# Cross attention of a decoder layer: the order of work on every engine laid out anew

**Trace summary.** The page is one execution under the profiler, slowest core; times in us unless marked ns, Lnnn a source line. Parts: engine busy times, 40 slices in busy tenths (PEclk is TensorE's granted clock), DMA queues, the critical chain, the costliest instruction groups (busy, mean ns, idle before and its releaser), DMA issues.

```text
span 1294.7 us, 26602 instructions
## 1 busy us (share of the span) xinstructions
PE 1109.1 (86%) x8525; PEld 921.0 (71%) x8525; DVE 847.6 (65%) x2149; ACT 679.1 (52%) x1435; POOL 636.6 (49%) x829
## 2 busy tenths in 40 slices
PE   7999975699878978897897988789799888899997
PEld 6888764577656756775665767567576766799997
DVE  7999974476558657665764766576476668465555
ACT  6999982355445535544553554455355554332222
POOL 5666771545555455545545554554555454511011
PEclk9999996999989999998999999899999999899999
DMA  2000101222112212222121222212112121200000
GB/s 82 7 11 6 31 2 43 77 50 62 44 44 50 62 42 50 52 54 49 44 62 42 50 53 53 50 46 61 41 42 56 48 53 38 86 6 7 8 10 9
DMA packets 47939, 54.38 MB, mean 42 GB/s; under 512 B 9152, under 2 KB 38848, under 8 KB 47680
## 3 DMA queue, kind: packets, MB, share of 16 engines
q1 hardware_dynamic: 47392, 52.50, 16.2%
q10 hardware_dynamic: 416, 0.20, 0.1%
HBM read 9.57 MB, written 1.05 MB: 8 GB/s over the span
## 4 chain that ended last, share of the span: by engine, by line
PE 49%; DVE 19%; POOL 14%; issue 11%; ACT 6%; DMA 1%; DVEq 0%; POOLq 0%; SPq 0%; ACTq 0%
PE ps L1214 8%; DVE xlow L1065 6%; PE ps L1203 5%; POOL xhalves L939 5%; PE ps L1648 4%; PE ps L1204 4%; PE ps L1180 4%; DVE xq_low L1052 4%; PE ps L1221 3%; ACT probs L517 3%; POOL xtotals L943 2%; PE ps L1629 2%; PE ps L1630 2%; PE ps L1631 2%; DVE xrsum_t L1075 2%
## 5 line engine op out<-in xcount | busy, mean ns | idle before, releaser
L1065 DVE TENSOR_REDUCE xlow<-ps 128x1 f32<-128x768 f32 x256 | 240.3, 953 | 275.4 <-PE ps L1180 275.2
L935 POOL TENSOR_TENSOR xhalves<-xprobs 128x1024 f32<-128x1024 f32 x64 | 151.8, 2372 | 196.3 <-ACT xprobs L995 195.8
L995 ACT ACTIVATE xprobs<-ps 128x1024 f32<-128x1024 f32 x192 | 193.7, 1026 | 101.7 <-PE ps L1204 100.6
L1203 PE MATMUL ps<-xq_both,xkeys 128*128 128x256 f32 x768 | 202.4, 298 | 27.3 <-DVE xlow L1065 26.9
L939 POOL TENSOR_TENSOR xhalves<-xhalves,xprobs 128x1024 f32<-128x1024 f32 x64 | 151.7, 2370 | 108.5 <-ACT xprobs L995 107.2
L1204 PE MATMUL ps<-xq_low,xkeys 128*128 128x256 f32 x768 | 194.4, 287 | 0.0
L1203 PEld LDWEIGHTS ps<-xq_both,xkeys 128*128 128x128 f32 x768 | 150.5, 196 | 44.0 <-DVE xlow L1065 39.5
L1214 PE MATMUL ps<-xprobs,xvals 128*64 128x256 f32 x1536 | 179.9, 383 | 1.3 <-ACT xprobs L995 1.3
L1204 PEld LDWEIGHTS ps<-xq_low,xkeys 128*128 128x128 f32 x768 | 150.6, 196 | 0.0
L1046 DVE TENSOR_TENSOR xkeys<-ps,xkeys 64x768 fp32r<-64x768 f32 x128 | 122.2, 955 | 40.9 <-ACT xkeys L967 37.9
L975 ACT ACTIVATE xq_edge<-ps 64x256 fp32r<-64x256 f32 x128 | 48.3, 377 | 186.1 <-PE ps L1162 184.5
(11 more groups left out here) (253 smaller groups left out, 2601.1 us busy)
## 6 DMA issues: line engine op xcount, KB each, us to landing
xkeys<-xkeys SPq DMA_DIRECT2D x128, 192.0 KB, 2.9
xq_both<-xq_edge SPq DMA_DIRECT2D x256, 64.0 KB, 2.0
ctx_in<-in_ctx SPq DMA_DIRECT2D x8, 256.0 KB, 3.2
w_rest<-in_L_ffn_w SPq DMA_DIRECT2D x2, 768.0 KB, 5.7
raw_kv<-in_L_xattn_Wkv SPq DMA_DIRECT2D x1, 1024.0 KB, 5.5
out<-state SPq DMA_DIRECT2D x8, 128.0 KB, 1.8
x_in<-in_x SPq DMA_DIRECT2D x7, 128.0 KB, 2.1
xkeys<-bar SPq DMA_DIRECT2D x48, 2.0 KB, 1.7
```

What stands on the lines that cost most here:

```text
L935: pool.tensor_tensor(halves[:, :, :, :], probs[:, n % 2, 0, :, :, :], probs[:, n % 2, 1, :, :, :], ALU.add).then_inc(summed_up, 1)
L995: nc.scalar.activation(probs[:, n % 2, part, :, :, :].rearrange("p h j q -> p (h j q)"), slot(slots.place("ST", b, i)), ACT.Exp, scale=-1. ...
L1065: dve.tensor_reduce(low[:, n % 2, t, at:at + 1], slot(slots.place("S", b, i), KEYS), AX.X, ALU.min).then_inc(low_ready, 1)
L1203: nc.tensor.matmul(o, keys[:, n % 3, h, BOTH, cols], q_both[:, n % 2, h, :], start=True, stop=False)
```

**Timings so far.**

| what | value |
|---|---|
| time, median of 3 runs (lowest to highest) | 1292.84 us (1292.7 to 1295.26) |
| the profiled execution: its time / its span | 1296.45 us / 1294.7 us |
| busy share of the span: PE, PEld, DVE, ACT, POOL | 86, 71, 65, 52, 49% |
| granted TensorE clock, mean of the run | 0.963 |
| 500 to 600 us: PE busy, DVE, ACT, POOL; clock | 82.94, 63.89, 50.17, 51.81 us; 0.97 |
| 600 to 700 us: PE busy, DVE, ACT, POOL; clock | 88.88, 67.86, 54.38, 52.21 us; 0.99 |
| 1160 to 1294 us (experts): PE busy | 128.01 of 134 us |
| first matmul of Q (L1160), records from 400 to 1100 us | 50, one for each pair |

**Computes.**

```python
xn = layer_norm(ctx, g1, b1); ln_lat = layer_norm(x, g2, b2)
q = ln_lat @ Wq                                              # 256 queries
k, v = split(concatenate([xn, ln_lat], axis=1) @ Wkv, 2)     # 512 + 256 keys
weight = einsum('bhld,bhnd->bhln', q * scale, k * scale)     # masked, softmax over n
out = einsum('bhln,bhnd->bhld', softmax(weight), v) @ Wout
x = layernorm(x + out)
```

**Patch.** The tables of places get new numbers on all five queues. By pair, and going round, TensorE's order is

- before: ST2(n), ST0(n+1), S2(n+2), K(n+3), PV(n), SUM(n), Q(n+3), S3(n+2), ST1(n+1), S0(n+3), S1(n+3), MT(n+2), V(n+2)
- after: ST2(n), S2(n+2), ST0(n+1), Q(n+3), S3(n+2), K(n+3), PV(n), SUM(n), S0(n+3), ST1(n+1), S1(n+3), MT(n+2), V(n+2)

VectorE's order per pair was S2, K0, K1, S3, SUMS, Q, RSUM, WIDE, NORM, S0, S1; it is now S3, Q, K0, K1, S0, S1, DIVIDE, S2, where DIVIDE is SUMS, RSUM, WIDE and NORM in one step. GpSimd's three additions of a pair stand together, with the links of the layer norms (N1, N2, N3) between one pair's and the next. The keys' three buffers are turned by one, and the constant rows and zeros that were written in one place at the passage from self-attention (AUX) are written between heads of the self-attention's batches 1 and 2, except for the buffer that is in use until then.

```diff
+        def edges(emit, kind, batch):
+            return [(head + 0.3, lambda i=i, head=head: emit(kind, batch * SH + head, 0, i))
+                    for i, head in enumerate((1, 3, 4, 7, 8, 9, 11, 12))]
...
-                                B: steps(emit, "Y", 1, 0.5, 1) + steps(emit, "AUX", 2, 2.9, 0.1)})
+                                1: edges(emit, "ZEROS", 1), 2: edges(emit, "EDGES", 2),
+                                B: steps(emit, "Y", 1, 0.5, 1) + steps(emit, "ZEROS", 2, 7, 0.1, 8) + steps(emit, "EDGES", 2, 7.5, 0.1, 8)})
...
-                a.tensor(pe, emit, {B: steps(emit, "K", 1, 4.5, 1) + steps(emit, "Q", 1, 4.6, 1)})
-                c.pe_order.run(emit, {B: steps(more, "H", r.AHEAD, 2, 1)}, left=[("Q", 0, 0), ("K", 0, 0)])
+                a.tensor(pe, emit, {B: steps(emit, "K", 1, 3.8, 1) + steps(emit, "Q", 1, 3.9, 1) + steps(emit, "S", 1, 5.8, 1)})
+                c.pe_order.run(emit, {B: steps(more, "H", r.AHEAD, 2, 1)}, left=[("Q", 0, 0), ("K", 0, 0), ("S", 0, 0)])
...
     pe_order = Order(B, UNITS, {
-        "K": by_pair(-7.5), "Q": by_pair(-5.9), "S": by_pair(-5.4, -5.25, -3.65, -1.85), "MT": by_pair(-1.05),
-        "ST": by_pair(0, 2.3, 3.45), "V": by_pair(-1), "PV": by_pair(4.85), "SUM": by_pair(4.86), "OUT": (1, 36.3),
-        "TC": (1, -13), "TX": (1, -14.5)}, beyond=("TX", "TC"), without=(("TX", 0), ("TC", 0)))
+        "K": by_pair(-7.32), "Q": by_pair(-8.16), "S": by_pair(-6.11, -5.31, -4.37, -3.35), "MT": by_pair(-0.72),
+        "ST": by_pair(-0.33, 2.67, 3.53), "V": by_pair(-0.64), "PV": by_pair(5.12), "SUM": by_pair(5.122),
+        "OUT": [36.23], "TC": [-14.03], "TX": [-15.03]}, beyond=("TX", "TC"), without=(("TX", 0), ("TC", 0)))
     dve_order = Order(B, UNITS, {
-        "K": by_pair(-6.8, -6.5), "Q": by_pair(-5.4), "S": by_pair(-5.0, -4.8, -3.5, -1.7),
-        "SUMS": by_pair(6.32), "RSUM": by_pair(6.62), "WIDE": by_pair(6.64), "NORM": by_pair(6.66),
-        "OUT": (1, 37), "NORMED": (KT, -17.5, 0.5),
-        "BAR": (1, -12), "Y": (1, -11),
-        "STATS": (KT, -32, 0.75), "NORM1": (2, -23.5, 0.75),
-        "NORM2": (1, 47), "XHI": (1, 51), "LOGITS": (1, 52)})
+        "K": by_pair(-6.66, -6.54), "Q": by_pair(-6.98), "S": by_pair(-6.25, -6.02, -5.37, -3.32),
+        "DIVIDE": by_pair(6.45), "OUT": [37.33], "NORMED": [-20.36, -19.45, -19.27, -18.04, -16.6, -16.33],
+        "BAR": [-12.9], "Y": [-12.2], "STATS": [-31.6, -29.9, -29.34, -28.99, -28.71, -28.17], "NORM1": [-25.04, -24.54],
+        "NORM2": [44.58], "XHI": [49.7], "LOGITS": [50.6]})
     act_order = Order(B, UNITS, {
-        "K": by_pair(-7.05), "Q": by_pair(-5.7), "V": by_pair(-0.6), "LOW": by_pair(-0.85),
-        "EXP": by_pair(0.4, 2.7, 3.85), "TC": (1, -12.5), "TX": (1, -14)}, beyond=("TX",), without=(("TX", 0), ("TC", 0)))
+        "K": by_pair(-8.71), "Q": by_pair(-9.31), "V": by_pair(-2.45), "LOW": by_pair(-2.75),
+        "EXP": by_pair(-2.18, 0.69, 1.71), "TC": [-15.64], "TX": [-16.69]}, beyond=("TX",), without=(("TX", 0), ("TC", 0)))
     pool_order = Order(B, UNITS, {
-        "FOLD": [4 * pair + at for pair in range(PAIRS) for at in (3.1, 4.25, 5.15)],
-        "Y": (1, -10.7), "N1": (5, -30.5, 1), "N2": (5, -24.5, 1),
-        "N3": (5, 40, 1), "XLO": (1, 53)})
+        "FOLD": by_pair(2.9, 2.9, 3.17),
+        "Y": [-11.02], "N1": [-28.74, -28.23, -27.2, -26.33, -25.55], "N2": [-24.48, -23.67, -23.61, -23.37, -21.93], "N3": [35.96, 36.01, 37.4, 37.54, 41.2], "XLO": [54.5]})
...
-            if kind == "SUMS":
+            if kind == "DIVIDE":
                 dve.wait_ge(full["SUM"], n + 1)
+                dve.wait_ge(pv_done, n + 1)
...
```

More of the change, by code:

```diff
@@ L214, in decoder_layer, with steps @@
         e = experts(nc, sem, sb, ps, slot, m, r, c, e_mem)
-        def steps(emit, kind, count, at, apart):
-            return [(at + i * apart, lambda i=i: emit(kind, 0, 0, i)) for i in range(count)]
+        def steps(emit, kind, count, at, apart, first=0):
+            return [(at + i * apart, lambda i=i: emit(kind, 0, 0, first + i)) for i in range(count)]
+        def edges(emit, kind, batch):
+            return [(head + 0.3, lambda i=i, head=head: emit(kind, batch * SH + head, 0, i))
+                    for i, head in enumerate((1, 3, 4, 7, 8, 9, 11, 12))]
         last = B - 1
@@ L249, in _ @@
                 emit, more = c.scalar(act), e.scalar(act)
-                a.scalar(act, emit, {B: steps(emit, "K", 1, 5, 1) + steps(emit, "Q", 1, 5.5, 1)})
+                a.scalar(act, emit, {B: steps(emit, "K", 1, 4.8, 1) + steps(emit, "Q", 1, 4.9, 1)})
                 c.act_order.run(emit, {1: steps(more, "UP", r.FIRST, 2, 2), last: steps(more, "EXP", 1, 27, 1), B: steps(more, "H", r.AHEAD, 5, 1)},
@@ L261, in _ @@
                                B - 2: steps(emit, "NORM1", 2, 4, 1),
-                               last: steps(emit, "NORMED", KT, 2, 0.5) + steps(emit, "Y", 1, 13, 1),
-                               B: steps(emit, "K", 2, 5.8, 0.7) + steps(emit, "Q", 1, 6.2, 1) + steps(emit, "BAR", 1, 7.6, 1)})
+                               last: steps(emit, "NORMED", KT, 2, 0.5) + steps(emit, "Y", 1, 13, 1)
+                               + steps(emit, "BAR", 1, 5.2, 1),
+                               B: steps(emit, "K", 2, 5, 0.7) + steps(emit, "Q", 1, 5.8, 1)})
                 c.dve_order.run(emit, {last: steps(more, "ROUTE", r.BEFORE_EXP, 20.5, 0.5)
@@ L386, in self_attention @@
     heads_ready = sem("a_heads_ready")
+    m.q_head_ready = q_head_ready
     m.self_wide = wide_ready, B * SG
@@ L837, in cross_attention @@
     sp_order = Order(B, UNITS, {
-        "BARS": [4 * n - 6.6 for n in range(3)], "KEYS": by_pair(-6.3), "QUERIES": by_pair(-4.1),
-        "KEEP": (1, -10), "CTX": (1, -17)})
+        "BARS": [4 * n - 8.4 for n in range(3)], "KEYS": by_pair(-6.2), "QUERIES": by_pair(-4.4),
+        "KEEP": [-10], "CTX": [-17]})
     slots = Turns(pe_order, ("TC", "TX", "K", "V", "S", "ST", "OUT"), SLOTS, 2)
@@ L883, in emit @@
         def emit(kind, b, par, i):
-            earlier = turns.before(kind, b, i) if kind != "AUX" else None
+            earlier = turns.before(kind, b, i) if kind not in ("ZEROS", "EDGES") else None
             if earlier:
                 wait(pool, *finished(*earlier))
[L889 to L903, removed]
+            if kind in ("ZEROS", "EDGES"):
+                rows = other if kind == "ZEROS" else first_row
+                parts = [(keys[rows[h], buffer, h, EDGE, :], -1.0) for buffer in (1, 2) for h in range(2)]
+                last = [(keys[rows[h], 0, h, EDGE, :], -1.0) for h in range(2)]
+                rows = other if kind == "ZEROS" else second_row
+                parts += [(queries[rows[h], :, h, :], 1.0) for queries in (q_edge, q_low) for h in range(2)]
+                part, value = (parts + last)[i]
+                if i < len(parts):
+                    pool.wait_ge(m.q_head_ready, b)
+                else:
+                    pool.wait_ge(*m.self_wide)
+                    pool.wait_ge(m.cross_lo, 3 * B)
+                value, ready = (0.0, zeros_ready) if kind == "ZEROS" else (value, rows_ready)
+                pool.memset(part.bitcast(F32), value).then_inc(ready, 1)
+                pool.wait_ge(ready, i + 1)
             if kind == "N1":
@@ L966, in emit @@
                 for h in range(2):
-                    nc.scalar.activation(keys[own[h], n % 3, h, EDGE, :], slot(slots.place("K", b, i), KEYS)[own[h], :],
+                    nc.scalar.activation(keys[own[h], (n + 1) % 3, h, EDGE, :], slot(slots.place("K", b, i), KEYS)[own[h], :],
                                          ACT.Copy).then_inc(k_hi_done, 1)
@@ L984, in emit @@
                 act.wait_ge(full["MT"], n + 1)
-                act.wait_ge(rows_ready, 6)
+                act.wait_ge(rows_ready, 8)
                 wait(act, full["ST"], PARTS * (n - 2))
@@ L1045, in emit @@
                 dve.wait_ge(k_hi_done, 2 * n + h + 1)
-                dve.tensor_tensor(keys[other[h], n % 3, h, BOTH, :], slot(slots.place("K", b, i // 2), KEYS)[own[h], :],
-                                  keys[own[h], n % 3, h, EDGE, :].bitcast(F32), ALU.subtract).then_inc(k_lo_done, 1)
+                dve.tensor_tensor(keys[other[h], (n + 1) % 3, h, BOTH, :], slot(slots.place("K", b, i // 2), KEYS)[own[h], :],
+                                  keys[own[h], (n + 1) % 3, h, EDGE, :].bitcast(F32), ALU.subtract).then_inc(k_lo_done, 1)
             if kind == "Q":
@@ L1066, in emit @@
                                   AX.X, ALU.min).then_inc(low_ready, 1)
-            if kind == "SUMS":
+            if kind == "DIVIDE":
                 dve.wait_ge(full["SUM"], n + 1)
+                dve.wait_ge(pv_done, n + 1)
+                if i == 0:
+                    wait(dve, full["OUT"], b)
                 dve.transpose(sums[:, :], ps[:, O_BANK + n % 2, S:2 * S]).then_inc(division, 1)
-            if kind == "RSUM":
                 dve.wait_ge(division, 3 * n + 1)
```

(19 more changed lines are left out.)

**Estimate beforehand.** The prediction took the kernel as bound by TensorE, idling for late results in cross attention; 86 us from waits, some 15 from the clock and 7 less 2 at the passage made about 106 us: 1187 us, between 1140 and 1240.

**Outcome.** Change in run time: -8.4%.

The kernel after takes 1184.89 us, median of four runs (1182.08 to 1188.66), against 1293.34 us before: a ratio of 0.9161, 95% interval 0.9127 to 0.9195, or 108.5 us less. The profiled execution of after took 1182.08 us, its span 1180.2 us, that is 114.5 us less than the span of before.

The account below looks back on a forecast made before the run.

Parts of the forecast that it names:

- TensorE is bound by late results, not by its own work: Cross attention: TensorE idles for late results from the round between PE, VectorE and GpSimd, 2.0 us of 14.0 a pair.
- Queries made some 4 us earlier are in time for the transpose: Cross attention: Q moves ahead of K, so the transpose of the minima should find its remainder done; wait 33.5 us.
- The three waits: SUM for totals 45.0 us, transpose for query remainder 33.5, ST for a minimum's slot 22.5; 129 us over 64 pairs.
- VectorE's work for the next batch will hold up slots: Cross attention: slots still held up here and there, so only two thirds of 129 us, 86 us, taken as removed.
- A clock that keeps up better, 15 us: Shorter idle stretches should keep up the clock, 0.97 between 500 and 600 us before: some 15 us.
- No work leaves TensorE: TensorE, cross attention: the change removes none of its work; no gain in time was counted for this.
- The passage, 7 us less 2 us: Ten microseconds of GpSimd constants on the chain, most moved: some 7 us gained, perhaps 2 us lost in self-attention.
- The strongest way to the other side: Q and K ahead of value products: late VectorE stops PE earlier; at 2.4 us a pair, about 1315 us.

Follow-up runs that it names:

- short additions: Kernel after, but GpSimd's three additions of a pair take 32 of each 256 columns from the second pair on, other sums left out: 1104.03 us.

**Why the time fell by 108 us, and where the prediction was off.**

**The main cause** is that two results reach TensorE in time: the queries' remainder, which the transpose of the minima needs, and GpSimd's totals, which the products of the sums (SUM) need. Putting the queries ahead of the keys on three engines, and GpSimd's three additions of a pair side by side, into the kernel before, and nothing else, took it from 1294.85 to 1208.25 us: 86.6 us of the 108.5 that the whole change brought. Each alone did its own part: with the queries early TensorE's 41.6 us of waiting at the transpose of the minima vanished and the time fell by 43.2 us; with the additions together the wait for the totals fell from 66.7 to 15.4 us and the time by 56.5 us. Putting only the additions apart again in the kernel after cost 89 us.

What the rest of the change brings is read from the spans of the profiled executions: with these two parts alone the first division came 15.6 us later than after the whole change, and the rounds between the first and the last division took 11.7 us longer. Of the 15.6 us, 7.8 are shown to be the constants. The 11.7 us were not taken apart.

That the value products come later in the round is not the cause. Their place after the keys, with SUM behind them, was the same before; and with the additions apart the longer way from ST2 (the last part of the scores with keys on the partitions) to SUM did not help: TensorE waited 93.2 us for the totals.

The steps of the prediction:

- *TensorE is bound by late results, not by its own work: right.* Its instructions are the same and its idle time fell by 82.3 us.
- *Queries made some 4 us earlier are in time for the transpose: right.* Their remainder was done 0.15 us ahead of the transpose before, in the median, and 4.0 us ahead of it after.
- *The three waits are worth 129 us and two thirds of that, 86 us, would go: the net was mis-sized and the way to it was different.* The waits fell almost wholly, from 135.2 to 6.9 us, and 59.5 us of waits for VectorE took their place. In the rounds between first and last division TensorE's idle time, stretch less busy time, went from 136.1 to 68.6 us, 67.5 us less in place of 86.
- *VectorE's work for the next batch will hold up slots: VectorE did hold TensorE up, but the prediction took it for work in the way.* Most of it was length that these steps only have while GpSimd adds: scalings of 0.34 us took up to 2.56 us. With the additions cut to an eighth of their columns the waits for key remainders and normed tokens, 39.6 us, went; the 17.1 us behind the logits stayed.
- *A clock that keeps up better, 15 us: this step failed in the rounds.* The mean granted clock there rose from 0.96 to 0.97, but TensorE worked as long at the lower of its two levels (1.2 GHz, granted 0.50) as before: 38 us of 63 us at that level before, 40 of 41 us after. Before, it stood idle for much of these stretches; after, hardly at all. Ahead of the first division its busy time at that level fell from 17 to 3 us, and its whole busy time there by 4.1 us.
- *No work leaves TensorE, so its busy time was given no term beside the clock's.* It was busy 27.2 us less in the rounds for the same instructions. Counting overlapping matmuls for the one that began first, the first products of ST fell by 16 us, the transposes of the minima by 12, the first product of Q by 11 and SUM by 9, while the first scores S rose by 13. That the end of a burst ahead of a wait counts as busy would fit, but was not shown.
- *The passage, 7 us less 2 us: mis-sized.* The first division came 18.9 us earlier. Writing the constants at the passage again gave back 7.8 us of it, so that term was nearly right; for the other 11.1 us the prediction had no term. The queries early and the additions together brought 3.3 us in the kernel before; keys, scores and mask rows also stand elsewhere at the passage, and what each of them brings was not tried.
- *The strongest way to the other side, a stop at Q for the division or at K for a minimum: did not happen.* Neither is among TensorE's larger waits after. (By the prediction's own figures 0.4 us more in each of 64 pairs makes 1318 us, not 1315.)

The predicted 1187 us lies 2 us from the measured 1184.89 because these errors largely cancel, and that is luck: 86, 15 and 5 us were forecast for the waits, the clock and the passage, and 67.5 us of idle time and 27.2 us of busy time in the rounds, 18.9 us ahead of them and 0.9 us behind them are what the spans show. These add up to 114.5 and not 108.5 us because the profiled execution of before, 1296.45 us, lies 3 us above the median of its kernel and that of after, 1182.08 us, 3 us below.

**What to carry to other kernels.**

On an engine whose steps run in a fixed order, a step that waits for another stage should not stand between two steps of a chain that TensorE needs soon: here that placing alone was worth 56 us in the kernel before and 89 us in the kernel after. When a shared bank or buffer makes one step wait for the remainder of another, make the producer early in the round; moving the queries ahead gave 43 us and brought 9.8 us of new waits. And when a wait is taken away, look at which engine is now closest to full and whether its steps keep their length.

**What was not expected of the hardware.**

VectorE's scalings with one input, from SBUF to SBUF, stretched here while GpSimd added two tensors: 0.34 us alone, up to 2.56 us beside an addition of 2.4 us. In the kernel after, five kinds of scaling (context, state twice, normed tokens and the mask row) make 88 instructions. Of the 59 that lasted over 0.7 us, 58 ran beside additions for more than 80% of their time, and 51 ended within 0.1 us of the end of one, seven mask rows 0.3 us behind it. Of the 29 shorter ones, 24 ran beside an addition for less than 0.05 us. The mask row's scaling had a mean of 0.41 us before, 2.32 us after, and 0.57 us with short additions. Steps that read PSUM kept their length in every run (the minima 0.953 us before and 0.955 after, the key remainders 0.955 and 0.954), as did the moments of 128x128, 0.28 us. GpSimd hardly noticed: its addition took 2.37 us before and 2.39 after. The Trainium skill's "GPSIMD Engine Reference", section "Specifications", says that GpSimd shares its SBUF interfaces with VectorE, and that instructions of VectorE in a two-port mode or with two SBUF inputs contend. The scalings here agree; no run shows what mode they were in.

So moving steps on two engines at once can lengthen them: the new order raised VectorE's busy time by 69.7 us without a single new instruction. The five kinds of scaling lasted 43.7 us in sum before, 116.6 us after and 38.7 us with short additions. The kernel before was not free of it: 14 of its 88 scalings ended with an addition.

A mean granted clock did not tell what the clock cost. Between the first and the last division it was 0.96 before and 0.97 after, with TensorE busy for 38 and 40 us at the lower level. With the additions together alone it was 1.00, with 1 us there; with the queries early as well 0.99, with 14 us; with the additions apart after the whole change 0.93, with 104 us. In the kernel after, products of ST started 0.21 us apart at the lower level (around 366 us) and 0.12 us apart at the upper one just behind it.
